# Two-layer graph attention in one kernel: the order of transfer requests and of VectorE's work within a step, and the size of some transfers

**Profiler page.** How to read it: one execution, slowest core, us unless ns; L and a number is a source line. 1 busy time by engine, 2 the same in 40 slices (tenths; PEclk the granted TensorE clock), 3 DMA queues, 4 the chain that set the end, 5 groups by cost and what they waited for, 6 DMA issues and landing times.

```text
span 1919.4 us, 27873 instructions
## 1 busy us (share of the span) xinstructions
PE 1609.0 (84%) x10052; PEld 966.3 (50%) x10052; DVE 1250.0 (65%) x2465; ACT 540.3 (28%) x805; POOL 878.9 (46%) x821
## 2 busy tenths in 40 slices
PE   8888578998889989889989898888898889999720
PEld 3333256665555556555555555555555555544310
DVE  5878456667775777467857775677566766763144
ACT  4444300122222222222222223122322232235226
POOL 2865400355443544345444444444444444568442
PEclk9999789999999999999999999999999999999965
DMA  7455565557565776567657665676467656635446
GB/s 235 179 217 200 184 229 182 197 183 263 193 205 161 250 258 208 157 232 259 225 171 258 224 227 161 227 251 221 160 224 257 227 165 197 233 119 181 138 154 224
DMA packets 180204, 395.10 MB, mean 206 GB/s; under 512 B 19424, under 2 KB 25568, under 8 KB 177120
## 3 DMA queue, kind: packets, MB, share of 16 engines
q1 hardware_dynamic: 174944, 376.51, 57.6%
q0 software_dynamic: 5120, 16.78, 2.7%
HBM read 335.55 MB, written 57.67 MB: 205 GB/s over the span
## 4 chain that ended last, share of the span: by engine, by line
PE 52%; DVE 21%; DMA 12%; issue 7%; ACT 3%; SPq 2%; POOL 2%; another core or an unknown queue 0%; DVEq 0%; ACTq 0%; POOLq 0%
PE S L687 23%; PE O L715 21%; DMA ring<-in_adjT 7%; PE X L644 4%; DVE work L1209 3%; DVE cand L1150 3%; DVE ring L1177 2%; DVE ring L1186 2%; PE O L644 2%; DMA big<-in_adj 2%; DMA v_scratch<-vring 1%; DVE yb L1080 1%; DVE ring L1387 1%; DVE big L1037 1%; ACT yb L874 1%
## 5 line engine op out<-in xcount | busy, mean ns | idle before, releaser
L687 PE MATMUL S<-yb,big 128*128 128x256 f16 x5376 | 680.7, 275 | 141.2 <-DVE ring L1186 119.4
L715 PE MATMUL O<-vring,ring 128*128 128x512 f16 x3072 | 747.5, 383 | 5.1 <-DMA vring<-v_scratch 4.0
L687 PEld LDWEIGHTS S<-yb,big 128*128 128x128 f16 x5376 | 515.7, 99 | 342.4 <-DVE ring L1186 118.5
L603 POOL TENSOR_TENSOR ring<-work,ring 128x512 f16<-128x512 f32 x256 | 304.6, 1190 | 792.4 <-ACT ring L874 792.4
L715 PEld LDWEIGHTS O<-vring,ring 128*128 128x128 f16 x3072 | 301.7, 99 | 284.1 <-issue 13.0
L1186 DVE TENSOR_TENSOR ring<-S,ring 128x256 f32<-128x256 f32 x512 | 214.4, 419 | 336.2 <-PE S L687 313.6
L981 ACT ACTIVATE work<-ring 128x512 f32<-128x512 f32 x256 | 160.7, 628 | 934.3 <-DVE ring L1177 917.3
L611 POOL TENSOR_TENSOR work<-work 128x512 f32<-128x512 f32 x248 | 349.8, 1410 | 0.0
L1191 DVE TENSOR_TENSOR ring<-S,ring 128x256 f32<-128x256 f32 x384 | 161.6, 421 | 98.6 <-PE S L687 59.8
L1209 DVE TENSOR_TENSOR work<-work,ring 128x512 f32<-128x512 f32 x248 | 209.8, 846 | 0.1
L1150 DVE MAX8 cand<-big 128x8 f32<-128x512 f32 x256 | 169.9, 680 | 11.3 <-DMA big<-in_adj 10.9
(11 more groups left out here) (126 smaller groups left out, 950.0 us busy)
## 6 DMA issues: line engine op xcount, KB each, us to landing
big<-x_scratch SPq DMA_DIRECT2D x128, 512.0 KB, 5.7
ring<-in_adjT SPq DMA_DIRECT2D x256, 256.0 KB
vring<-v_scratch SPq DMA_DIRECT2D x256, 256.0 KB
big<-in_adj SPq DMA_DIRECT2D x256, 256.0 KB
y_scratch<-yb SPq DMA_DIRECT2D x8, 1792.0 KB, 5.8
yb<-y_scratch SPq DMA_DIRECT2D x8, 1792.0 KB, 10.3
ring<-in_xT SPq DMA_DIRECT2D x8, 1024.0 KB, 6.4
v_scratch<-vring SPq DMA_DIRECT2D x32, 256.0 KB, 3.8
```

The costliest lines, as they stand in the source:

```text
L603: pool.tensor_tensor(ring16[:, e % SLOTS, 1, :], pf[:, e % NPF, :], ring16[:, e % SLOTS, 0, :], ALU.subtract).then_inc(lo_done, 1)
L687: mm = pe.matmul(bank, keys_of(p, keys, a, c), yb[:, b % 2, queries, m, c, :], start=(start and c + a + m == 0), stop=(c == 1 and a == 1), ...
L715: mm = pe.matmul(O[j][:, :], ring16[:, e % SLOTS, a, j * P:(j + 1) * P], vring[:, e % NV, m, :], start=(k + a + m == 0), stop=(k == NT - 1 ...
```

**Starting point.**

| | before |
|---|---|
| median of 3 runs | 1917.89 us (1917.34 to 1921.27) |
| the profiled execution | 1921.15 us, span 1919.4 us, granted clock 0.957 |
| busy, share of the span | PE 84%, DVE 65%, POOL 46%, ACT 28% |
| PE busy from 0 to 240 us | 190.4 us |
| PE busy from 1000 to 1200 us | 179.4 us, DVE 137.4 us, DMA share 0.63 |
| chain that ended last, by engine | PE 52%, DVE 21%, DMA 12%, issue 7% |

**Task.**

```python
# layer 0
q, k, v = x @ Wq.T + bq, x @ Wk.T + bk, x @ Wv.T + bv
a = q @ k.T / sqrt(512) + adj + adj
x = layernorm(x + softmax(a) @ v)
# layer 1: 8 heads of 64
feats = einsum('nf,hfd->hnd', x, W)
dense = leaky_relu(e_self[:, :, None] + e_neigh[:, None, :], 0.2) + NEG_INF * (1 - adj)
out = relu(softmax(dense) @ feats + b)
x = layernorm(x + out)
```

**Modification.** Nothing is computed differently. On SyncE the pieces are requested last in a step, behind values, both chunks and the pair; the loads of `y` (1,792 KB), of `W1` (1 MB) and of the first layer's rows (1 MB) are cut into parts of 256 KB or 512 KB that are spread over steps; in the prologue a group's `y` is stored at the end of the next group and not at its start, and block 0's `y` is loaded a group earlier, with group 6's written to another place. On VectorE one piece is scanned between the reads of the last side and last chain product and the rest after that last read (before: about half before the third pair of reads, half before the last), and the eviction of features comes ahead of the subtraction. On TensorE two products with the values come ahead of the transpositions at a turn. In the prologue, ScalarE's and VectorE's evictions of the values and of the keys come ahead of the query sums.

```diff
-                if g >= 1:
-                    store_y(g - 1)
@@ group NB - 1 of the prologue
-                    sp.wait_ge(u_set, 2)
-                    sp.wait_ge(w1_out, 16)
-                    for c in range(3):
-                        load_adj(c)
-                    sp.wait_ge(y_out[0], 16 * (NB // 2))
-                    load_y(0)
@@ end of each group
                     load_x(g + 2)
+                if g >= 1:
+                    store_y(g - 1)
+                if g == NB - 2:
+                    sp.wait_ge(y_out[0], 16 * (NB // 2 - 1))
+                    for k in range(7):
+                        load_y_part(0, k)
+                    sp.wait_ge(u_set, 2)
+                    sp.wait_ge(w1_out, 16)
+                    for c in range(3):
+                        load_adj(c)
                 store_s4(g)
@@ SyncE, ahead of the steps and in them
-            load_y(1)
             for s in range(STEPS + 6):
-                for h in range(2):
-                    e = 2 * (s - LAG) + h
+                e = 2 * (s - LAG)
+
+                def load_chunks(h):
                     if 0 <= e < NC:
-                        sp.wait_ge(pv_done, e + 1)
-                        if e + NV < NC:
-                            load_v(e + NV)
+                        sp.wait_ge(pv_done, e + h + 1)
+                        if e + h + NV < NC:
+                            load_v(e + h + NV)
                     if 2 * s + h + 3 < NC:
                         load_adj(2 * s + h + 3)
-                    if h == 0:
-                        for p in pieces_at(s + 1):
-                            load_piece(p)
+
+                load_chunks(0)
                 if s + NX < NCP:
                     sp.wait_ge(chain_done, 4 * (s + 1))
                     load_pair(s + NX)
+                load_chunks(1)
+                for p in pieces_at(s + 1):
+                    load_piece(p)
...
+                if r < 2 and 2 <= b < NB:
+                    sp.dma_start(w1s[(b + 1) % 2][:, r * 2048:(r + 1) * 2048], w1_d[:, r * 2048:(r + 1) * 2048]
+                                 ).then_inc(w1s_in, 16)
+                if r < 7 and b in (0, 1):
+                    if r == 0 and b == 1:
+                        sp.wait_ge(chain_done, 4 * NP)
+                    load_y_part(b + 1, r)
+                if 8 <= r < 15 and 2 <= b < NB - 1:
+                    load_y_part(b + 1, r - 8)
...
+                for t in range(2 * (s - NCP), 2 * (s - NCP) + 2):
+                    if 0 <= t < NT - JB:
+                        load_x1(t)
@@ TensorE
+                if multiplying:
+                    values(e, 0)
+                    values(e, 1)
                 for j in range(JB):
                     b = block_at(s, 2 + j)
                     if b is not None:
                         transpose_x1(b * JB + j)
-                if multiplying:
-                    values(e, 0)
-                    values(e, 1)
@@ ScalarE, prologue
                 value_hi(g * JB)
                 value_hi(g * JB + 1)
+                if 1 <= g < NB - 1:
+                    x_hi(g + 1)
+                value_hi(g * JB + 2)
+                value_hi(g * JB + 3)
                 if g >= 1:
                     query_sums_hi(g - 1)
-                if 1 <= g < NB - 1:
-                    x_hi(g + 1)
+                sums_hi(g)
...
@@ VectorE, prologue
                 if g >= 1:
-                    query_sums_lo(g - 1)
+                    queries_lo(g - 1)
                 value_lo(g * JB)
+                value_rows(g * JB + 2)
                 value_lo(g * JB + 1)
+                value_rows(g * JB + 3)
                 if 1 <= g < NB - 1:
                     x_lo(g + 1)
+                value_lo(g * JB + 2)
+                value_lo(g * JB + 3)
+                if g >= 1:
+                    query_sums_lo(g - 1)
+                sums_lo(g)
...
@@ VectorE, steps
-                if exponent:
-                    subtract(e)
                 for j in range(JB):
                     b = block_at(s, 3 + j)
                     if b is not None:
                         evict_feats(b * JB + j)
+                if exponent:
+                    subtract(e)
...
-                scans(0)
                 if scoring:
                     dve.wait_ge(side_read, 3 * s + 2)
                     read_chain(s, 2, 1, 1)
...
-                scans(1)
+                scans(pieces[:1])
                 if scoring:
                     read_chain(s, 3, 1, 0)
...
+                scans(pieces[1:])
```

More of the change, by code:

```diff
@@ L156, in adj_resnorm_kernel @@
         yt = work[:, 2048:4096].rearrange("p (r c n) -> p r c n", r=4, c=2)
+        y_at = [yb[:, g % 2] for g in range(NB)]
+        y_at[NB - 2] = ring[:, 8:15, :].rearrange("p s n -> p (s n)").bitcast(F16).rearrange(
+            "p (r a c n) -> p r a c n", r=7, a=2, c=2)
         w1s = [yb[:, k, 0:4].rearrange("p r a c n -> p (r a c n)") for k in range(2)]
@@ L338, in store_y, with load_y_part @@
                 sp.wait_ge(y_lo, 3 * (g + 1))
-                sp.dma_start(y_d[g], yb[:, g % 2].rearrange("p r a c n -> p (r a c n)")).then_inc(y_out[g % 2], 16)
-            def load_y(b):
-                sp.dma_start(yb[:, b % 2].rearrange("p r a c n -> p (r a c n)"), y_d[b]).then_inc(y_in[b % 2], 16)
+                sp.dma_start(y_d[g], y_at[g].rearrange("p r a c n -> p (r a c n)")).then_inc(y_out[g % 2], 16)
+            def load_y_part(b, k):
+                sp.dma_start(yb[:, b % 2, k].rearrange("p a c n -> p (a c n)"), y_d[b, :, k * 1024:(k + 1) * 1024]
+                             ).then_inc(y_in[b % 2], 16)
             def load_pair(p):
@@ L357, in load_adj @@
                     sp.wait_ge(pv_done, c - SLOTS + 1)
+                if c == 8:
+                    sp.wait_ge(y_out[0], 16 * (NB // 2))
                 sp.dma_start(ring[:, c % SLOTS, :], adj_t[k * P:(k + 1) * P, b * QB:(b + 1) * QB]
@@ L403, in load_piece, with load_x1 @@
                              ).then_inc(piece_in[p % NSC], 16)
[L405 to L409, removed]
+            def load_x1(t):
+                sp.wait_ge(x1_out[t % JB], (t // JB + 1) * 16)
+                sp.dma_start(x1r[:, t, :], x1_d[t * P:(t + 1) * P, :]).then_inc(x1r_in[t // 16], 16)
             for k in range(NV):
@@ L459, in _ @@
                         sp.dma_start(f_d[t * P:(t + 1) * P, :], xr[:, j, :]).then_inc(f_out, 16)
[L460 to L463, removed]
+                if s == NCP:
                     sp.wait_ge(chain_done, 4 * NCP)
-                    load_x1(e)
+                for t in range(2 * (s - NCP), 2 * (s - NCP) + 2):
+                    if 0 <= t < NT - JB:
+                        load_x1(t)
             for j in range(JB):
@@ L693, in chain_product @@
                     if p % NP == 0:
-                        pe.wait_ge(y_in[p // NP % 2], (p // NP // 2 + 1) * 16)
+                        pe.wait_ge(y_in[p // NP % 2], (p // NP // 2 + 1) * 7 * 16)
                     pe.wait_ge(x_in[p % NX], (p // NX + 1) * 16)
@@ L763, in feats @@
                 if j == 0 and b < NB - 2:
-                    pe.wait_ge(w1s_in, (b + 1) * 16)
+                    pe.wait_ge(w1s_in, (b + 1) * 32)
                 weights = w1s[(b + 3) % 2 if b < NB - 2 else 0].rearrange("p (a c n) -> p a c n", a=2, c=KC)
@@ L903, in queries @@
                 else:
-                    act.wait_ge(y_lo, 3 * g)
+                    act.wait_ge(y_lo, 3 * g - 1)
                     act.wait_ge(yt_set, 4 * g)
@@ L909, in queries @@
                                          scale=HALF_SCALE * Y_UP / (W_UP * XT_UP)).then_inc(y_copied, 1)
-                if g >= 2:
+                if 2 <= g and g != NB - 2:
                     act.wait_ge(y_out[g % 2], g // 2 * 16)
+                if g == NB - 2:
+                    act.wait_ge(u_set, 2)
+                    act.wait_ge(w1_out, 16)
                 act.wait_ge(y_copied, (g + 1) * KC)
-                scaled(yb[:, g % 2, 0, 0], ypf[:, 0:2, 0:QH], 1.0).then_inc(y_hi, 1)
-                scaled(yb[:, g % 2, 1:3, 0], ypf[:, 2:4, :].rearrange("p c (h n) -> p h c n", h=2), 1.0).then_inc(y_hi, 1)
+                scaled(y_at[g][:, 0, 0], ypf[:, 0:2, 0:QH], 1.0).then_inc(y_hi, 1)
+                scaled(y_at[g][:, 1:3, 0], ypf[:, 2:4, :].rearrange("p c (h n) -> p h c n", h=2), 1.0).then_inc(y_hi, 1)
             def query_sums_hi(g):
                 act.wait_ge(yt_set, 4 * (g + 1))
-                scaled(yb[:, g % 2, 3:7, 0].rearrange("p r c n -> p r (c n)"), yt.rearrange("p r c n -> p r (c n)"), 1.0
+                scaled(y_at[g][:, 3:7, 0].rearrange("p r c n -> p r (c n)"), yt.rearrange("p r c n -> p r (c n)"), 1.0
                        ).then_inc(y_hi, 1)
@@ L942, in _ @@
                     scaled(w1p[:, 0], w1f, W_UP).then_inc(w1_hi, 1)
-                value_hi(g * JB + 2)
-                value_hi(g * JB + 3)
-                sums_hi(g)
                 queries(g)
@@ L1076, in queries_lo @@
```

(17 more changed lines are left out.)

**After the run.** Change in run time: -7.8%.

The kernel takes 1769.67 us (median of four), before 1917.62 us; three of the four runs took 1765.7 to 1772.0 us (median 1767.35), one was disturbed (2853.6 us, granted clock 0.555) and is left out of the ratio. The ratio is 0.9223, 95% interval 0.919 to 0.9255. The predicted 1808 us was 38 us too high, and the time lies just under the low end of the range, 1775 us.

What follows compares the result with a forecast made beforehand. The prediction held that in the long stretch of steps TensorE sets the pace, losing time only to unread banks. Savings of 90 us (steps), 15 (prologue) and 5 (end) made 110 us, hence 1808 us, range 1775 to 1852 us.

Steps and rivals of the forecast that it cites:

- What bounds the kernel: In the long stretch of steps, about 345 to 1690 us, TensorE sets the pace, losing time only to unread banks.
- The main cause: In the steps, scans ahead of the last chain read and piece requests ahead of adj_t; 97.6 us of TensorE waits in 980.
- One reading: In the steps' timeline, a scan of 0.68 us stands ahead of the last chain read, and TensorE then idles 1.17 us.
- Pieces hold nothing back any more: In SyncE's queue, piece requests no longer delay anything; before, SyncE sat 11.1 us on them; no separate gain given.
- The turns: At the turns, features leave before a subtraction, acting on TensorE's 28.1 us of waits for their evictions.
- the steps, 90 us: In the long stretch of steps, two thirds of the 134 us removable wait are saved: 90 us.
- Prologue, 15 us: In the prologue, value and last stores beside large y transfers lie on the chain; with the new eviction order, 15 us.
- The end, 5 us: At the kernel's end, smaller loads save 5 us, an estimate.
- The other side: In most of the 110 steps, late pieces stop VectorE ahead of the last chain read: about 1925 us; slower, chance 0.03.
- The sum: Over the whole kernel, the gains of steps, prologue and end together: 110 us.

**Why the prediction was right in direction, and too cautious in size.**

The kernel went from 1917.62 to 1769.67 us, 148 us, where 110 were forecast. The main cause lies in the 110 steps with scoring and values: VectorE's scans put behind its last chain read, SyncE's requests of pieces put last in a step, and, at the turns, features evicted ahead of a subtraction and products with the values ahead of transpositions. These three orders alone took the old kernel to 1810.02 us. The rest came from the prologue and from cutting large transfers.

**What bounds the kernel: right.** The claim was that in these 110 steps TensorE sets the pace and loses time only to banks not yet read. Of the 153.9 us by which the span of the traced executions shrank, 116.4 lie there (1330.8 to 1214.4 us). TensorE's idle time in the stretch went from 141.5 us (1331 less 1189.5 busy) to 43.2 us (1214 less 1170.8).

**The main cause: two orders that work only together, named side by side.** The claim was that a scan stands ahead of the last chain read, and that requests of pieces hold back `adj_t`. Both are true. But put into the old kernel alone, the new order of scans gave 28 us, and the new order of requests made it 12 us slower; both together gave 77 us, ratio 0.9609 (0.9583 to 0.9635). The reason is a loop between two in-order engines. SyncE waits for slots that VectorE's scans free, 8.4 us for the fourth piece of a step with three slots, and holds values and `adj_t` behind them. VectorE waits for what SyncE loads, with the reads that TensorE needs behind its scans. With scans late and requests in the middle, `adj_t` was late: VectorE's side reads waited 41.0 us for it between 600 and 1500 us, against 27.3 before, and TensorE waited 14.3 us for values. With requests late and scans early, VectorE waited 20.7 us for pieces, before 9.1, and TensorE 78.9 us for chain reads, before 63.2. With both late, VectorE waited 27.1 us for pieces at little cost, since at most one scan stands ahead of the last read, and TensorE 22.5 us for chain reads.

One reading was too simple. In the step where TensorE idled 1.17 us before the change, its bank was complete at 892.9 us and was read at 894.80; the scan took 0.68 us of that, and the results of a finished row stood ahead of the scan. They still stand ahead of the last chain read: in the changed kernel TensorE idled 0.58 us at 796.58 behind such a row.

The Trainium skill, "DMA: Bandwidth & Descriptors", section "Anatomy of one DMA — SWDGE (gpsimd) path", says that DMA engines do not wait on semaphores and that any such wait happens on the issuing sequencer before dispatch. The trace of the scan order alone agrees, for transfers that SyncE issued: for 8.4 us between the third piece's request and the fourth's SyncE issued nothing, the fourth left when the scan had ended, and the values followed 0.4 us after that. The Trainium skill's "PSUM — Partial Sum Buffer", section "Engine vs sequencer instructions", calls VectorE's queue strict FIFO; the 0.68 us scan that ran in the kernel before while a complete bank waited for its read agrees.

**Pieces hold nothing back any more: wrong.** The claim was that requests of pieces, put last in a step, no longer delay anything. But behind them stand the next step's requests. In the changed kernel SyncE still waited 168.2 us for scans, before 328.7, and stood for 4.4 to 8.1 us on the fourth piece of each of the 26 steps with four (154 us together). Three of TensorE's five waits for a part of `y`, 5.8 of their 6.8 us, come from this: each of these parts was requested right behind a fourth piece that had stood for 4.5 to 5.2 us. At a turn after the change:

```profile
1358.37 7.14 SPq L411 DMA_DIRECT2D big<-in_adj  x4
...
1365.55 0.43 SPq L346 DMA_DIRECT2D yb<-y_scratch  x1
...
1369.07 1.49 PE L701 MATMUL S<-yb,big 128*128 128x256 f16 x12 [1.81 <-DMA yb<-y_scratch]
```

The part is requested 3.5 us before its first use. Still the cut transfers pay, if little: with all three orders and whole transfers the 110 steps took 1220.5 us, with all of the change 1214.4.

**The turns: right.** The claim was that evicting features ahead of a subtraction removes TensorE's wait for them. That order, with two products with the values ahead of the transpositions, gave 33 us alone, ratio 0.9827 (0.9791 to 0.9863). Three steps at each of six turns went from 14.84 to 12.94 us, 34.1 us together. Which of its two halves does it was not tried.

**The term that failed: the steps, 90 us, which gave 116.4.** It was two thirds of 134 us, scaled from the waits at chain reads and features alone. TensorE's idle time fell by 98.3 of 141.5 us, 69%, so the fraction was about right and 8 us too small. What was put at nothing is the rest, 18.1 us: TensorE was also recorded as busy for less time over the same matmuls (1189.5 to 1170.8 us, 18.7 us). Two things account for it, by estimates from these traces. Its granted clock stood at 1.2 GHz for 23.9 us of this stretch before and for 3.4 us after; 20.5 us less at half speed are worth 10 us at most. And the profile counts the end of each run of matmuls as busy: six scoring products are recorded as 0.82 us and twelve as 1.47, so each further one adds 0.11 us, and the last before a pause stands for about 0.18 us more. The pauses fell from 106 to 49, which makes another 10 us. So that second part was idle time too, and the waits that could be removed were larger than the list of waits says. The two stretches, before and after (columns: stretch, its length, PE, PEld, DVE, ACT, POOL busy, granted clock, DMA share, GB/s):

```profile
359.00:1690.00 1331.00, 1189.46 (x7819) 752.99 (x7820) 913.88 (x1887) 331.02 (x512) 621.57 (x569) 0.99 0.63 213
```

```profile
330.00:1544.00 1214.00, 1170.78 (x7816) 752.23 (x7814) 897.04 (x1887) 331.06 (x512) 610.01 (x569) 1.00 0.70 235
```

**Prologue, 15 us: mis-sized too, 29.2.** The prologue and step 0 gave 21.9 us, and steps 1 to 17 another 7.3. With the old order of evictions put back into the changed kernel, step 1 started 9.9 us later than after the change and 12.0 us earlier than before. So the stores and loads of `y`, read rightly off the chain, gave 12.0 us up to step 1, and the eviction order, which had been lumped in, 9.9. The 7.3 us lie in two steps: steps 1 and 2 took 11.08 and 7.87 us before, and 5.85 each after. The chain before shows why; the last store of `y` (6.66 us, from 241.93) ended at 248.6, then came the request of block 1's whole `y`, and a chunk of `adj_t` requested behind it took 7.3 us to land:

```profile
248.97 7.32 DMA ring<-in_adjT
...
256.80 2.41 PE S L687 x12
```

So these 7.3 us belong to the same store and load, together with 6.8 us at a granted clock of 1.2 GHz in the steps behind the wait, which are gone after the change. With scans, requests and turns all changed but the transfers whole, steps 1 to 17 took 108.9 us, after the change 103.0. How much of it comes from the earlier store and how much from loading `y` in parts was not tried.

**The end, 5 us, an estimate: 8.2.** Values alone and the last stage gave 5.3 + 2.9 us. With the three orders but whole loads the values alone took 121.5 us, with all of the change 116.4, so the gain there comes with the smaller loads. The 2.9 us are within scatter: executions of one last stage took 102.3 to 107.8 us.

**The other side:** pieces that land late and stop VectorE in front of the last chain read. It did happen, and was priced by the request order alone: 12 us slower. In the whole change late pieces delayed only one scan a step, which VectorE could afford. The 1925 us named for it does not come out of its own terms: 1.2 us more in each of the 110 steps are 132 us, in half of them 66 us, which on top of the kernel before make about 2050 or 1984 us. That the request order alone measured 1931.92 us, close by, is luck.

**The sum** was 110 us where the traces show 153.9: 90 against 116.4, 15 against 29.2, 5 against 8.2.

**What to carry to other kernels.**

When two in-order engines wait for each other (a loader for slots, a consumer for data), look at what stands behind each wait: work with a deadline goes ahead, work with slack goes last, and on both engines at once, for one side alone can gain little or lose. Count slots against the largest number of items in one step, not the mean: a fourth piece with three slots turned one request into an 8 us stop of the whole queue, and such stops are still in the changed kernel, where a request moved to the end of a step stands ahead of the next step's. And the waits listed in a trace are not the whole prize: each pause also hides a little idle time in what counts as busy (about 0.18 us here), and some of the time at the lower clock may go with the pauses.

**What the runs showed of the hardware that was not expected.**

TensorE's granted clock fell in a pause and came back with work. In the changed kernel TensorE waited 16.5 us, up to 219.96 us; the clock stood at 1.2 GHz from 208.6 to 225.6 us. In the prologue and step 0 it stood there for 44.4 us before, for 30.7 us with the moved stores but the old eviction order, and for 23.9 us after; in the 110 steps for 23.9 us before, 13.7 us with the three orders, and 3.4 us after. But fewer idle microseconds did not always mean less time at 1.2 GHz: with the order of scans alone, or that of the turns alone, TensorE idled 109.3 and 107.3 us in these steps, before 141.5, and the clock stood low for 30.7 and 34.1 us, before 23.9. The Trainium skill, "TensorE: Matmul & The Clock Gate", part 1 on the clock gate, says that the clock is throttled by default and that activity releases it; the fall in the 16.5 us pause and the return after it agree. No run here set the clock apart from the waits.
